# Two sums of the activations in the first batch: GpSimd in the place of VectorE

### Which function is being tuned?

```python
x = x + jnp.einsum('bsi,boi->bso', x, weight[ids])      # x: (8, 512, 2048)
Bx = jnp.einsum('bni,bri->bnr', x, B[ids])
out = x + jnp.einsum('bnr,bor->bno', Bx, A[ids])        # scaling is 1
```

### What was edited?

The two `s2` sums of batch 0 (pieces 0 and 1) leave VectorE's program. GpSimd makes them with the same operation on the same tiles: piece 0 at the head of its program, piece 1 behind the first accumulating transfer and ahead of the second. They count on a semaphore of their own, for which ScalarE waits before it makes `hi6`; the numbers of VectorE's later operations go down by two.

```diff
-           ("s1", 1): 7, ("s2", 0): 8, ("lo5", 1): 9, ("s2", 1): 10, ("lo6", 0): 11, ("lo6", 1): 12,
-           ("lo4", 0): 13, ("lo4", 1): 14}
+           ("s1", 1): 7, ("lo5", 1): 8, ("lo6", 0): 9, ("lo6", 1): 10, ("lo4", 0): 11, ("lo4", 1): 12}
 for piece in range(2):
     for n, name in enumerate(("s3", "lo7", "a22_a12", "s4", "lo3")):
-        X_FIRST[name, piece] = 14 + 5 * piece + n + 1
+        X_FIRST[name, piece] = 12 + 5 * piece + n + 1
...
-    return 24 * b + 12 + X_OPS[name] + 6 * piece
+    return 24 * b + 10 + X_OPS[name] + 6 * piece
...
+        pool_summed = sem("pool_summed")
...
                     if first and u in (5, 6):
-                        act.wait_ge(x_op_done, X_FIRST["s2", u - 5])
+                        act.wait_ge(pool_summed, u - 4)
                         split_form(5, u - 5, (x_raw[A11], x_raw[A12])[u - 5])
...
+            def sum_first_x(piece):
+
+                raw, less = ((x_raw[A11], x_raw[A21]), (x_raw[A12], a21_second))[piece]
+                pool.wait_ge(x_op_done, X_FIRST["s1", piece])
+                nc.gpsimd.tensor_tensor(raw, raw, less, SUB).then_inc(pool_summed, 1)
+
...
                 for u in range(len(ROWS[b])):
+                    if b == 0 and u in (0, 2):
+                        sum_first_x(u // 2)
                     for g in SUMMED:
                         if SOURCE[g] == START[b] + u:
                             sum_w(g, this)
...
                 if u == 4:
-                    dve.wait_ge(x_op_done, X_FIRST["s1", 0])
-                    sub(x_raw[A11], x_raw[A11], x_raw[A21]).then_inc(x_op_done, 1)
                     dve.wait_ge(x_hi_ready, X_HI_FIRST["hi5", 1])
                     split_form(4, 1, a21_second)
                 if u == 5:
-                    dve.wait_ge(x_op_done, X_FIRST["s1", 1])
-                    sub(x_raw[A12], x_raw[A12], a21_second).then_inc(x_op_done, 1)
```

### What did one profiled run look like?

How to read it: one execution, slowest core, us unless ns; L and a number is a source line. 1 busy time by engine, 2 the same in 40 slices (tenths; PEclk the granted TensorE clock), 3 DMA queues, 4 the chain that set the end, 5 groups by cost and what they waited for, 6 DMA issues and landing times.

```text
span 1385.0 us, 25801 instructions
## 1 busy us (share of the span) xinstructions
PE 1369.9 (99%) x8963; PEld 1255.3 (91%) x8963; DVE 1276.2 (92%) x1632; ACT 932.5 (67%) x1415; POOL 98.0 (7%) x116
## 2 busy tenths in 40 slices
PE   8999999999999999999999999999999999999997
PEld 7999988899888998889988999889998899988897
DVE  7899999899998999989999899998999989999885
ACT  6446667677676766776767676676766676776663
POOL 1000001100011000110001100110001100011000
PEclk9999999999999999999999999999999999999998
DMA  9987879998699987999779997899878998789843
GB/s 307 276 265 242 277 247 266 296 288 283 218 305 281 296 267 217 307 289 299 269 203 323 274 307 249 236 302 277 295 248 252 299 289 278 258 249 290 251 150 123
DMA packets 111810, 368.70 MB, mean 266 GB/s; under 512 B 12096, under 2 KB 25408, under 8 KB 111680
## 3 DMA queue, kind: packets, MB, share of 16 engines
q1 hardware_dynamic: 95840, 309.37, 63.4%
q0 software_dynamic: 15552, 56.63, 22.8%
q10 hardware_dynamic: 288, 1.05, 0.2%
HBM read 304.09 MB, written 62.91 MB: 265 GB/s over the span
## 4 chain that ended last, share of the span: by engine, by line
PE 94%; DVE 2%; issue 1%; DMA 1%; ACT 1%; SPq 0%; POOL 0%; POOLq 0%; DVEq 0%; ACTq 0%
PE tb L1204 37%; PE tb L1217 30%; PE tb L1212 21%; PE bx L1147 4%; PE ta L1160 2%; DMA kept<-xT 1%; DVE w_lo L874 1%; DVE w_raw L871 1%; DVE form L874 0%; ACT w_hi L563 0%; PE bx_second L1230 0%; DVE kept L871 0%; DVE kept L874 0%; SPq L419 0%; PE ta L1245 0%
## 5 line engine op out<-in xcount | busy, mean ns | idle before, releaser
L563 ACT ACTIVATE w_hi<-w_raw 128x1024 fp32r<-128x1024 f32 x448 | 474.5, 1059 | 370.6 <-PE tb L1204 226.9
L874 DVE TENSOR_TENSOR w_lo<-w_raw,w_hi 128x1024 fp32r<-128x1024 f32 x448 | 546.3, 1220 | 78.9 <-ACT w_hi L563 77.1
L1204 PE MATMUL tb<-form,w_hi 128*128 128x512 f32 x2240 | 560.2, 392 | 0.0
L1217 PE MATMUL tb<-form,w_lo 128*128 128x256 f32 x3584 | 502.2, 283 | 0.4
L1217 PEld LDWEIGHTS tb<-form,w_lo 128*128 128x128 f32 x3584 | 479.5, 191 | 23.4 <-DVE w_lo L874 1.7
L1204 PEld LDWEIGHTS tb<-form,w_hi 128*128 128x128 f32 x2240 | 407.6, 189 | 78.7 <-DVE nu L871 1.1
L1212 PE MATMUL tb<-form,w_hi 128*128 128x256 f32 x2685 | 351.2, 284 | 3.0 <-DVE form L874 2.3
L1212 PEld LDWEIGHTS tb<-form,w_hi 128*128 128x128 f32 x2685 | 336.9, 192 | 8.6 <-ACT kept L563 2.5
L871 DVE TENSOR_TENSOR w_raw<-w_raw 128x1024 f32<-128x1024 f32 x204 | 248.4, 1218 | 0.0
L853 POOL DMA_DIRECT2D w_raw<-wT x52 | 47.6, 933 | 824.9 <-DVE w_lo L874 821.8
L874 DVE TENSOR_TENSOR form<-kept,form 128x1024 fp32r<-128x1024 f32 (+2 forms) x82 | 91.2, 1114 | 3.4 <-ACT form L563 3.2
(11 more groups left out here) (57 smaller groups left out, 661.2 us busy)
## 6 DMA issues: line engine op xcount, KB each, us to landing
w_raw<-wT SPq DMA_DIRECT2D x396, 512.0 KB, 5.6
kept<-xT SPq DMA_DIRECT2D x66, 512.0 KB, 6.3
outT<-y SPq DMA_DIRECT2D x56, 512.0 KB, 6.1
outT<-y POOLq DMA_DIRECT2D x56, 512.0 KB, 7.9
w_raw<-wT POOLq DMA_DIRECT2D x52, 512.0 KB, 8.4
x_first<-xT SPq DMA_DIRECT2D x46, 512.0 KB, 6.8
a_raw<-aT SPq DMA_DIRECT2D x56, 128.0 KB, 6.6
outT<-kept SPq DMA_DIRECT2D x16, 256.0 KB, 2.6
```

Of the source, the lines that this page charges most:

```text
L563: return nc.scalar.activation(out, in_, COPY)
L874: return nc.vector.tensor_tensor(out, a, b, SUB)
L1204: last = nc.tensor.matmul(pair_bank(g), weights, form[f][:, k * TOKENS:(k + 1) * TOKENS], start=begins, stop=False, skip_group_check=True)
L1217: last = nc.tensor.matmul(bank(g), w_lo[g % 2][:, k * P:(k + 1) * P], form[f][:, at(2 * k)], start=False, stop=k == KT - 1, skip_group_che ...
```

### How fast was the old version?

| | |
|---|---|
| time, median of 3 | 1387.11 us (1386.73 to 1387.32) |
| time of the profiled execution | 1386.62 us |
| its span | 1385.0 us |
| TensorE (PE) busy | 1369.9 us, 99% |
| VectorE (DVE) busy | 1276.2 us, 92% |
| ScalarE (ACT) busy | 932.5 us, 67% |
| GpSimd (POOL) busy | 98.0 us, 7% |
| chain that ended last | PE 94%, DVE 2%, issue 1%, DMA 1%, ACT 1% |

### What was expected?

TensorE, busy 99% of the span, was taken to bound the kernel. 1387.1 - 1.0 = 1386.1 us, or 1384.4 if the clock stays up; predicted 1386.0 us, range 1384.0 to 1387.4.

### Did it help?

The edit hardly moved the run time (+0.21%).

| | before | changed |
|---|---|---|
| median of 16 runs | 1387.32 us (1385.79 to 1387.78) | 1390.04 us (1387.98 to 1392.15) |
| ratio, 95% interval | | 1.0021 [1.0013, 1.0029] |
| profiled execution | 1386.62 us, span 1385.0 | 1389.51 us, span 1387.9 |
| GpSimd busy | 98.0 us | 104.7 us |

The kernel became slower by 2.7 us, 0.21%. The forecast was 1386.0 us, faster.

A forecast was written before the change was run, and what follows sets the result against it.

The forecast's parts named there:

- That taking the first sum from VectorE gives back 1.0 us: Before P6's first product: P5's second low part can start at about 26.0 us instead of 27.01, saving 1.0 us.
- the case that the clock stays up: After TensorE's early idle time: shorter idling may avoid about 3.4 us at clock 0.50, saving 1.7 us; chance a third.
- That the second sum was off the path: It runs while ScalarE splits weights; the chain goes through the high part at 32.04 us, so removal saves nothing more.
- That VectorE keeps its time beside GpSimd: VectorE's adds beside GpSimd's in the tail kept their time, so no cost was counted for the moved sums.
- That GpSimd's sum takes 2.5 us: One GpSimd operation of 1024 columns takes 2.5 us; sums ready about 21.3 and 27.4 us, needed at 27.3 and 31.0.
- That the moved transfers do no harm: Two of three accumulating transfers issued from 24.03 us move back 2.5 us; their weights are wanted only after 38 us.
- The strongest way to a slower kernel that was named: Delayed accumulating transfers land late, TensorE idles some 2.5 us net, clock falls again: 1389.8 us; slower by over 0.2% given 0.05.

### Why was the prediction wrong?

The cause of the loss: while GpSimd reads its two operands from SBUF, VectorE can't run an operation whose two operands both lie in SBUF, and it stands still until GpSimd ends. Twice a VectorE operation of 1.2 us, a low part of P5's form, became one of 3.3 us, on the path to the first P6 product. These two holds cost 4.2 us. With GpSimd's sums cut to 16 of 1024 columns, and every wait kept, the kernel took 1385.15 us against 1386.52 for the kernel before on that chip; with full sums it took 1389.63 there (with the second sum behind all three accumulating transfers). The difference is 4.48 us. With GpSimd filling the same tiles with a constant, which writes as much and reads nothing, no VectorE operation was stretched, and the kernel took 1384.49 us against 1386.59.

In the profiled executions of the kernel before and the changed one, which lie 2.9 us apart, the rows add up: 4.2 us for the holds, 0.85 us because a transfer landed later in that execution, 1.06 us back for the sum that left VectorE, and 1.2 us back because the low clock fell into a stretch where TensorE waited anyway. The late transfer isn't the change's doing: in the five kernels of the experiments the VectorE operation that waits for it began between 17.50 and 18.35 us, 17.50 with the fills and 18.07 with 16 columns.

- **That taking the first sum from VectorE gives back 1.0 us: right in sign and near in size.** In the rows of the changed kernel the sum's absence brings VectorE forward by 1.06 us. With the GpSimd sums nearly empty the kernel gained 1.4 us, with fills in their place 2.1 us, between the 1.0 us of the sum and the 2.7 us that were named for the case that the clock stays up. In the profiled execution of both, the granted clock never fell to 0.50 (1.2 GHz) behind the idle time, where before it did for some 3.4 us. In the one with fills, the second half of the first P6 product began 0.7 us earlier (33.70 for 34.40), and the next product 1.9 us earlier (36.05 for 37.94): 0.7 us from VectorE and 1.2 us from the clock. It is 0.7 and not 1.0 because in that execution a transfer landed later, and VectorE began the raw sum of P5's second piece at 23.94 us and not at 23.60. The forecast put the low clock at 1.7 us. In these rows it costs 1.2 us in 16 matmuls and 0.1 in the 16 behind them (2.04 us for 1.92), so this term, which stood only in the case with the clock up, was some 0.4 too large.
- **That the second sum was off the path: right.** With only the first sum on GpSimd and the second back in VectorE's program, the kernel took 1387.16 us, 2.0 us above the one with 16 columns, and one hold is 2.1 us. VectorE still waited for ScalarE behind that sum.
- **That VectorE keeps its time beside GpSimd: wrong, and this is the step that failed.** The evidence was the tail, where VectorE's pairs of adds lasted 1.28 us beside GpSimd's sums and 1.29 us ahead of them. The tail of the changed kernel shows the same:

```profile
1378.58 1.29 DVE L879 TENSOR_TENSOR kept<-ta,kept 128x512 f32<-128x512 f32 x2 [0.59 <-PE ta L1249]
1379.79 1.28 DVE L879 TENSOR_TENSOR kept<-tb,kept 128x512 f32<-128x512 f32 x2
1379.82 2.50 POOL L874 TENSOR_TENSOR kept<-y,kept 128x512 f32<-128x512 f32 x2 [78.31 <-ACT y L563]
```

  These adds take one operand from `ta` or `tb`, which are in PSUM, and one from `kept`, in SBUF. The operations in the first batch's start take both from SBUF. The rows were right and were read for a case that they don't hold. (No run here changes only where an operand lies, so that PSUM is what spared the adds is read from these rows and not tested.) This term of the sum was 0 us in the forecast and 4.2 us in fact, which turns a gain of 1.4 us into a loss of 2.7.
- **That GpSimd's sum takes 2.5 us: nearly right.** It took 2.3 us once VectorE was out of its way, and 3.3 us by its row, since it too waited about 1.0 us for a VectorE operation that was under way. It was ready in time for ScalarE both times; being late was never the trouble.
- **That the moved transfers do no harm: right.** With the second sum put behind all three accumulating transfers, which then went out from 25.48 us, the kernel took 1389.63 us, and the loss stayed at 3.1 us. The strongest way to a slower kernel that was named, late transfers, was the wrong mechanism, though the time it gave (1389.8 us) is near the measured one. That nearness is luck.
- **That the clock may stay up (given a third): it didn't in the changed kernel.** In the profiled execution it fell to 0.50 earlier, near 33 to 36 us in place of 35 to 38. There TensorE waited for VectorE soon after anyway, and 1.2 of the 4.0 us by which the first P6 product's second half was late (38.44 us for 34.40) came back in the matmuls behind, at full clock.

The Trainium skill has this rule: "SBUF — State Buffer", section "Who interferes with whom", says that a VectorE instruction with two SBUF inputs contends with a GpSimd instruction that reads SBUF, and not with one that only writes. The section "SBUF: two separate sides" adds that the one that starts first holds the shared ports for its whole instruction. The runs agree: 3.36 us for 1.23 beside a reading sum, 1.22 us beside a fill, and GpSimd's 16 columns taking 1.13 us behind a VectorE operation. For one input outside SBUF there are only the tail's rows, 1.28 us beside a GpSimd sum.

What stays open is where the scatter comes from and what sets the clock. The changed kernel's runs lie 4.2 us apart from lowest to highest; the kernel before has 2.0 us beside it, and 3.4 and 3.7 us on the two chips of the experiments, so a larger scatter isn't shown. The changed kernel's fastest run, 1387.98 us, had a mean granted clock of 0.999 and the slowest, 1392.15 us, 0.996, so the clock may have a part in it. Two profiled executions show that part without the start: the changed kernel's (1389.51 us) and the one with the second sum behind the transfers (1392.10 us, the slowest of its 11) began the second half of the first P6 product at 38.44 and 38.46 us. In the second the clock fell to 0.50 only there, these 16 matmuls took 3.63 us and not 2.36, and the next product began 1.3 us later. That is half of the 2.6 us between them.

### What carries over to other kernels?

Before work moves from VectorE to GpSimd, list what VectorE runs in that time and where its operands lie: here each operation with both in SBUF waited for a GpSimd sum that reads SBUF, so moving a VectorE operation of 1.2 us to GpSimd at 2.3 us can cost VectorE more than it saves. VectorE kept its time beside GpSimd where one of its operands lay in PSUM (the tail's adds, 1.28 us), and where GpSimd only wrote (the fills, 1.22 us). When a row seems to show that two engines don't disturb each other, check that its operands lie in the same memories as those of the case at hand.

### What did the runs show of the hardware?

- The hold is mutual and lasts for the whole operation: GpSimd's 16-column sum took 1.13 us, about what the VectorE operation in front of it had left (1.06 us); VectorE's low part ended 1.1 us after GpSimd did, which is nearly its whole length.
- A held operation looks busy: its row begins when it would have begun and is simply long (3.36 us for 1.23), with no idle time and no releaser. So the busy time of VectorE rose from 1276.2 to 1278.3 us, though it had two operations fewer.
- A fill of 128x1024 by GpSimd (0.95 and 1.27 us by its rows) beside VectorE operations with both operands in SBUF held nothing.
- The granted clock fell to 0.50 for 3.4 us in the profiled executions of the kernel before, of the changed one and of two others (second sum behind the transfers; first sum only on GpSimd), and for 6.8 us with only the second sum on GpSimd. It stayed at 1.00 in this stretch in the two kernels that gained. What the low clock costs depends on what TensorE does then: the same 16 matmuls took 3.54 us before, 2.36 in the changed kernel, where the low clock had already passed. What makes it fall or stay isn't shown: these are single executions, and the mean granted clock of the kernel before ranges from 0.994 to 0.999 over its runs.
